# Bias rows of a sparse graph attention: weighted column sums on VectorE, or more matmuls on TensorE

### Which function is being tuned?

```python
q = x @ Wq.T + bq ;  k = key @ Wk.T + bk ;  v = value @ Wv.T + bv      # N = 4096 rows, D = 512
scores = (q @ k.T) / sqrt(N) * adj             # adj: 4096 x 4096, 0/1, few ones a row
scores = where(abs(scores) < 1e-5, -1e9, scores)
y = (softmax(scores) @ v) @ Wm.T + bm
out = layernorm(x + y)                         # everything float32
```

### Which lines change?

The three bias rows are computed by TensorE alone. VectorE no longer sums over chunks. For beta it writes four small columns (bv's chunks in column 126 of a zeroed buffer, `at_beta`), for w and u it spreads each bias chunk over 128 columns (`wide_q`, `wide_k`, eight instructions of 128x128); TensorE multiplies each chunk with its weight chunk and accumulates. beta's matmuls now stand directly behind G and ahead of value unit 0, and bm enters by a matmul with a contraction of one row. ScalarE's wait for `beta_sb` ahead of its first value copy is gone.

```diff
-        sel_beta = sb("sel_beta", [P, P])
-        bm_row = sb("bm_row", [1, D])
+        sel_beta = sb("sel_beta", [1, P])
...
+        bm_row = score[0:1, 0:D]
...
             # TensorE, behind G
+            pe.wait_ge(wide_sb, DC)
+            pe.wait_ge(bm_in, 16)
+            for e in range(DC):
+                nc.tensor.matmul(bank[6][:, :], at_beta[:, e, :], m_right[:, e, :], start=(e == 0), stop=False)
+            nc.tensor.matmul(bank[6][:, :], sel_beta[:, :], bm_row, start=False, stop=False)
             for t in range(3 * DC):
                 value_rows(t)
-                if t == DC:
-                    pe.wait_ge(beta_sb, DC + 1)
-                    nc.tensor.matmul(bank[6][:, :], sel_beta[:, :], beta_sum, start=True, stop=False)
...
             # TensorE, behind M and the bias product
-            pe.wait_ge(w_sum_sb, DC)
-            pe.wait_ge(u_sum_sb, DC)
+            pe.wait_ge(wide_bias_sb, 2 * DC)
             pe.wait_ge(prep_sb, DC + 2)
-            for n, row_sum in enumerate((w_sum, u_sum)):
-                nc.tensor.matmul(bank[n][:, :], ones[:, :], row_sum, start=True, stop=True).then_inc(prep_ps, 1)
+            for n, (w, wide) in enumerate(((w_left, wide_k), (w_right, wide_q))):
+                for e in range(DC):
+                    mm = nc.tensor.matmul(bank[n][:, :], wide[:, e, :], w[:, e, :], start=(e == 0), stop=(e == DC - 1))
+                mm.then_inc(prep_ps, 1)
...
             # ScalarE, in front of the copy of value unit 0
-                if t == 0:
-                    act.wait_ge(beta_sb, DC)
...
             # VectorE, start
+            nc.vector.memset(at_beta, 0.0).then_inc(filled, 1)
...
+            for e in range(DC):
+                nc.vector.tensor_copy(at_beta[:, e, P - 2:P - 1], cst[:, C_B + 2 * DC + e:C_B + 2 * DC + e + 1]
+                                      ).then_inc(wide_sb, 1)
...
-            for e in range(DC):
-                dve.wait_ge(weights2_in[e], 32)
-                add_part(beta_sum, m_right, 2, e, beta_sb)
-            dve.wait_ge(bm_in, 16)
-            dve.wait_ge(beta_sb, DC)
-            nc.vector.tensor_tensor(beta_sum[0:1, :], beta_sum[0:1, :], bm_row[:, :], ALU.add).then_inc(beta_sb, 1)
...
             # VectorE, behind reduce_tile(2)
-                    dve.wait_ge(weights_in, 32)
-                    for e in range(DC):
-                        add_part(w_sum, w_left, 1, e, w_sum_sb)
-                        add_part(u_sum, w_right, 0, e, u_sum_sb)
+                    for wide, n in ((wide_q, 0), (wide_k, 1)):
+                        for e in range(DC):
+                            nc.vector.tensor_scalar(wide[:, e, :], ones[:, :], cst[:, C_B + n * DC + e:C_B + n * DC + e + 1],
+                                                    None, ALU.mult).then_inc(wide_bias_sb, 1)
```

More of the change, by code:

```diff
@@ L138, in build @@
         keyT_flat = keyT[:, :, :].rearrange("p a k -> p (a k)")
-        at_rest = keyT_flat[:, 512:1024].rearrange("p (e k) -> p e k", e=DC)
-        beta_sum = score[:, :]
+        at_beta, at_rest = (keyT_flat[:, i * 512:(i + 1) * 512].rearrange("p (e k) -> p e k", e=DC) for i in range(2))
+        bm_row = score[0:1, 0:D]
         adj_flat = adj_g[:, :, :, :].rearrange("p b c k -> p (b c k)")
-        w_sum, u_sum = (adj_flat[:, i * 512:(i + 1) * 512] for i in range(2))
+        wide_q, wide_k = (adj_flat[:, i * 512:(i + 1) * 512].rearrange("p (e k) -> p e k", e=DC) for i in range(2))
         x_buf = sb("x_buf", [P, XB, D])
@@ L192, in build @@
         bias_dot = sem("bias_dot")
-        beta_sb = sem("beta_sb")
+        wide_sb = sem("wide_sb")
         spare_ps = sem("spare_ps")
         spare_sb = sem("spare_sb")
-        w_sum_sb = sem("w_sum_sb")
-        u_sum_sb = sem("u_sum_sb")
+        wide_bias_sb = sem("wide_bias_sb")
         u_sb = sem("u_sb")
@@ L384, in _ @@
             sp.dma_start(cst[:, :], consts).then_inc(cst_in, 16)
-            sp.dma_start(bm_row[:, :], bm).then_inc(bm_in, 16)
+            sp.dma_start(bm_row, bm).then_inc(bm_in, 16)
             sp.dma_start(w_left, wq.rearrange("(e p) d -> p e d", p=P)).then_inc(weights_in, 16)
@@ L973, in _ @@
             nc.vector.memset(at_rest, 0.0).then_inc(filled, 1)
+            nc.vector.memset(at_beta, 0.0).then_inc(filled, 1)
             nc.vector.memset(sel_beta[:, :], 0.0).then_inc(filled, 1)
-            dve.wait_ge(filled, 6)
+            dve.wait_ge(filled, 7)
             nc.vector.memset(sel_beta[:, P - 2:P - 1], 1.0).then_inc(filled, 1)
+            for e in range(DC):
+                nc.vector.tensor_copy(at_beta[:, e, P - 2:P - 1], cst[:, C_B + 2 * DC + e:C_B + 2 * DC + e + 1]
+                                      ).then_inc(wide_sb, 1)
             nc.vector.tensor_tensor(small[:, 0:DC], cst[:, C_B:C_B + DC], cst[:, C_B + DC:C_B + 2 * DC], ALU.mult
```

### What does the profiler show before the change?

One profiled execution on the slowest core, in us unless ns is written; L12 is line 12 of the kernel. 1 busy time (PEld: TensorE's weight loads), 2 busy tenths in 40 slices (PEclk: granted clock), 3 DMA queues, 4 the chain that ended last, 5 costly groups with the idle time before them and its releaser, 6 DMA issues.

```text
span 478.0 us, 5715 instructions
## 1 busy us (share of the span) xinstructions
PE 442.9 (93%) x1536; PEld 243.6 (51%) x1536; DVE 335.2 (70%) x907; ACT 213.9 (45%) x471; POOL 254.8 (53%) x258
## 2 busy tenths in 40 slices
PE   6999999999997938999999999999999999999872
PEld 2444444444443414665565656555556665656541
DVE  0358554699339922888898889888987988555774
ACT  1233323333332203343754745556545646547585
POOL 3110003000770007778877777777777777777740
PEclk9999999999999968999999999999999999999996
DMA  8999999999999984999999678999996785765753
GB/s 316 372 220 261 288 284 271 190 280 291 253 293 276 252 274 134 239 237 300 269 273 337 194 227 254 236 319 325 280 339 184 213 277 164 227 186 174 232 160 114
DMA packets 42037, 119.74 MB, mean 250 GB/s; under 512 B 7109, under 2 KB 11973, under 8 KB 40978
## 3 DMA queue, kind: packets, MB, share of 16 engines
q0 software_dynamic: 19008, 70.59, 59.1%
q1 hardware_dynamic: 15842, 28.92, 17.0%
q10 hardware_dynamic: 7152, 19.83, 11.2%
HBM read 140.62 MB, written 17.83 MB: 331 GB/s over the span
## 4 chain that ended last, share of the span: by engine, by line
PE 43%; DVE 15%; DMA 14%; POOL 11%; issue 9%; ACT 7%; DVEq 0%; POOLq 0%; ACTq 0%
PE bank L543 19%; PE bank L552 8%; DMA big<-xT 5%; DMA key_g<-key,index 5%; POOL key_g L432 4%; PE bank L586 3%; PE bank L665 3%; POOL adj_g L454 3%; POOL v_g L443 3%; PE bank L685 3%; PE bank L598 3%; DMA big<-adj_tiles 3%; DVE y_buf L1212 2%; PE bank L645 2%; ACT L891 2%
## 5 line engine op out<-in xcount | busy, mean ns | idle before, releaser
L552 PE MATMUL bank<-big,M 128*128 128x456 f32 x288 | 124.5, 559 | 9.7 <-DMA big<-xT 9.7
L543 PE MATMUL bank<-y_buf,big 128*128 128x512 f32 x256 | 111.3, 594 | 0.7 <-ACT y_buf L821 0.7
L443 POOL DMA_INDIRECT v_g<-table,index x72 | 76.7, 1065 | 36.8 <-issue 19.5
L432 POOL DMA_INDIRECT key_g<-key,index x72 | 74.5, 1035 | 30.8 <-issue 21.0
L454 POOL DMA_INDIRECT adj_g<-adj_cols,index x72 | 75.8, 1053 | 22.0 <-issue 19.8
L423 POOL DMA_DIRECT2D big<-adj_tiles x36 | 20.6, 573 | 115.7 <-PE bank L543 60.6
L543 PEld LDWEIGHTS bank<-y_buf,big 128*128 128x128 f32 x256 | 48.2, 190 | 60.3 <-issue 58.8
L1003 DVE TENSOR_TENSOR big<-big 128x1824 bf16<-128x1824 bf16 x36 | 39.6, 1101 | 49.3 <-DMA big<-adj_tiles 49.1
L552 PEld LDWEIGHTS bank<-big,M 128*128 128x128 f32 x288 | 50.7, 194 | 42.4 <-issue 40.3
L665 PE MATMUL bank<-keyT,qT 128*114 128x256 f32 x288 | 68.5, 381 | 0.8 <-ACT keyT L861 0.5
L685 PE MATMUL bank<-v_g,probT 128*114 128x512 f32 x140 | 65.8, 592 | 0.0
(11 more groups left out here) (117 smaller groups left out, 523.9 us busy)
## 6 DMA issues: line engine op xcount, KB each, us to landing
big<-adj_tiles POOLq DMA_DIRECT2D x36, 912.0 KB, 10.8
x_buf<-x SPq DMA_DIRECT2D x36, 256.0 KB, 6.3
out<-y_buf SPq DMA_DIRECT2D x35, 256.0 KB, 4.3
big<-valueT ACTq DMA_DIRECT2D x8, 1024.0 KB, 10.4
big<-xT SPq DMA_DIRECT2D x7, 912.0 KB, 9.9
table<-qT ACTq DMA_DIRECT2D x5, 1024.0 KB, 24.7
table<-y_buf ACTq DMA_DIRECT2D x3, 1024.0 KB, 23.9
big<-xT ACTq DMA_DIRECT2D x2, 912.0 KB, 21.3
```

Of the source, the lines that this page charges most:

```text
L432: pool.indirect_dma_start(key_g[:, b, c, :], None, key, bass.IndirectOffsetOnAxis(index[:, t, c:c + 1], 0), bounds_check=N - 1, oob_is_err ...
L443: pool.indirect_dma_start(v_g[:, b, c, :], None, table, bass.IndirectOffsetOnAxis(index[:, t, c:c + 1], 0), bounds_check=N - 1, oob_is_err ...
L543: mm = nc.tensor.matmul(bank[4 + t % 2][:, :], col_buf[nb % 2][:, d, k * P:(k + 1) * P], G[:, d, :], start=(d == 0), stop=(d == DC - 1))
L552: mm = nc.tensor.matmul(ps[:, 0:QR], M[:, d, a * P:(a + 1) * P], col_buf[nb % 2][:, d, 0:QR], start=(d == 0), stop=(d == DC - 1))
```

### What were the times without the change?

| what | value |
|---|---|
| median of 3 runs | 479.92 us |
| the profiled execution, its own time | 479.92 us |
| its span in the profile | 478.0 us |
| TensorE busy | 442.9 us, 93% |
| VectorE busy | 335.2 us, 70% |
| GpSimd busy | 254.8 us, 53% |
| ScalarE busy | 213.9 us, 45% |
| bytes moved by DMA | 119.74 MB |

### Did it help?

Change in run time: +1.6%.

The changed kernel takes 487.02 us in the median of 4 runs (486.71 to 488.02), the kernel before 479.49 us on the same chips (478.45 to 480.06). The ratio is 1.0165, with a 95% interval of 1.014 to 1.0188: 7.5 us slower, where +6.3 us and 486.2 us were forecast. The ratios in this document leave out executions that took over 1.5% more than the fastest of their kernel, two each of `tiles_ahead` and `ahead_sp`; the medians are over all. Two profiles of the same kernel differ by 2 to 3 us at single points, so small differences between single profiles say nothing.

What follows compares the result with a forecast made beforehand. Bound: TensorE's own work up to 150 us, then the xT transfer its progress starts. TensorE's +7.78 us became +6.5 at the value units' end and +6.3 at the loop: 479.9 + 6.3 = 486.2 us, range 482.5 to 488.6.

Steps and rivals of the forecast that it cites:

- TensorE's added time: Preparation: the extra beta, w and u matmuls add +7.78 us on TensorE from about 79 us on.
- The one-row matmul: Beta's matmul with a one-row contraction, behind G: costs as much as a full one, 0.858 us.
- VectorE's relief worth nothing: Preparation: the 3 to 4 us saved on VectorE gain nothing, as later reductions wait for adjacency tiles.
- GpSimd's +5.1: End of the lists: GpSimd's first gather starts +5.1 us later, at 124.0.
- xT issued at 156.4, landed at 182.3: End of preparation: the second xT block is issued +6.5 us later, at 156.4, and lands at about 182.3.
- that leaves the DMA engines 5.7 to 6.6 us behind: DMA idle time around tiles 10 to 12 leaves this lag at the full stretch's start, kept until xT lands.
- The loop starts between +5.1 and +7.8: Start of the loop over tiles: +6.3 us later, between GpSimd's lag of +5.1 and TensorE's of +7.8.
- The clock: Fifth projection, after the xT wait: TensorE's clock is still down, at 0.50, the lower level of 1.2 GHz.
- The shift passes through: Loop over tiles: no edit touches it, so its late start of +6.3 us reaches the end unchanged.
- Rival 1: All of the delay passes on, or more: +7.8 us and up, 487.7 to 489; chance 0.21.
- Rival 2: The xT wait hides the delay, xT landing at 176 as before: 479.9 or at most 1.5 us more; chance 0.12.
- rival 3: xT takes under about 18 us through less queue sharing, so TensorE does not wait: 475.1 us; chance 0.05.

Runs made afterwards that it cites:

- tiles_ahead: Kernel before the change, with adjacency tiles 16 and 17 issued ahead of the first gathers and tile 18 ahead of the third: 0.9894, 476.49 us against 480.15.
- ahead_sp: Kernel before the change, with tiles 16 and 17 ahead of the first gathers and the second xT block issued on SP's queue: 0.9896, 476.02 us.
- pe_only: Kernel before the change, with its three bias matmuls each issued four times and all sums left on VectorE: 1.0158, 488.34 us against 481.15.
- beta_only: Only beta's five matmuls behind G, w and u still summed on VectorE, against the kernel before: 1.0087, 484.82 us against 481.15.
- the repeat: The changed kernel measured once more, as yardstick for later variants, against the kernel before: 1.0179, 488.06 us.
- both halves: Two runs against the kernel before: only beta's matmuls changed (1.0087, 484.82 us), and only those of w and u changed (1.0126, 487.02 us).
- wu_only: Only the eight matmuls of w and u, beta still summed on VectorE, against the kernel before: 1.0126, 487.02 us against 481.15.
- early_all: The changed kernel with adjacency tiles 10 to 15 all released earlier; ratio to the kernel before 1.0162, the changed kernel beside it 1.0179.

### Why was the prediction right, and where it was not?

- *TensorE's added time.* Right: value unit 0 at 24.16 (forecast 24.19), w and u at 79.34 (79.5), the first of the second lists 6.8 us later than before (6.5). `pe_only` shows that it is a sufficient cause.
- *The one-row matmul.* A little low: from its start in the chain at 23.18 to value unit 0 at 24.23 it takes 1.05 us, where I took 0.858. "The weight loads lie beside the matmuls" failed at this one (see the last section). The Trainium skill says that a single matmul with a contraction of 32 takes as long as one of 128 ("TensorE: Matmul & The Clock Gate", section "Why this matters for your kernels"); with one row, 1.05 us beside 0.86, the trace agrees that a short contraction saves nothing.
- *VectorE's relief worth nothing.* Right as far as the runs can tell: the eight new instructions take 1.65 us instead of the forecast 1.5, and no gain stands out of some 2.5 us of noise.
- *GpSimd's +5.1.* Right: the first gather at 124.12 (124.0), tile 17 issued at 135.12 (135.0). It took 14.45 us to land, not 12.82, so a wait of 0.23 us was left where I had none.
- *xT issued at 156.4, landed at 182.3.* Issued at 156.76; awaited until 180.53 in one execution and 183.12 in another. The forecast lies between them, but its reasoning is not borne out. The step "that leaves the DMA engines 5.7 to 6.6 us behind" charged the idle time at 80 to 100 us, where `beta_only` has no such idle time and its xT lands as long after its issue (26.3 us) as before (26.1). The 25.92 us of the earlier trace rows added to the issue at 156.4 would have given the same 182.3; that the two sums agree is luck.
- *The loop starts between +5.1 and +7.8.* TensorE entered it at +3.8 in one execution, outside these bounds, and at +6.8 in the other; GpSimd at +6.2 and +6.8. GpSimd's way into the loop, by the last table store, is not in the prediction, though it waited 15.17 us for that store in the kernel before.
- *The clock.* 0.51 in the stretch 180 to 185 us; the fifth projection took 5.49 us (5.86 in the second execution), 6.19 before. Right.
- *"The shift passes through" the loop.* This step failed. It put the loop's own part at nothing. In the first profiled execution TensorE's lag of 3.8 us becomes 3.3 at the output of tiles 1 to 8, about 5 from tile 9 and 6.1 to 6.3 from tile 20 on; in the second it is 6.2 to 6.8 up to tile 18 and 8.1 at the end. Measured from the later of the two engines' starts, the loop adds -0.2 and about +1 us in these two, and -0.7 to +3.5 over all variants. The waits for key gathers grow on the way (1.55 us at tile 9 of the first, where it was 0.19). The median is +7.5 against +6.3, and +8.5 in the repeat: inside the range, with this term mis-sized by 1 to 2 us.
- *Rival 1* (+7.8 and up, "the loop falls into a slightly worse rhythm") is nearer to the runs in its reason than my forecast. Rival 2 is refuted by xT, which was awaited until 180.5 and later, and by both halves; rival 3, which needed under about 18 us for xT, by the more than 23 us that it took in every variant of this schedule, on SP's queue too.

### What carries over to other kernels?

An engine without gaps in the stretch where others wait is the wrong place for work that a waiting engine does for nothing: ten more float32 matmuls of 0.86 us cost 7.5 us, and the 8.35 us wait behind them hid only 0.8 to 2.5 us of it, because the awaited transfer was issued by the delayed engine's progress. Where a wait is for a transfer, ask whether its issue moves with the delay before calling it slack, and when you test an idle stretch of the DMA engines, check that the idle time is gone and not moved: releasing early tiles earlier only moved it and gave nothing, while moving late tiles ahead of the gathers filled another such stretch, and that kernel was about 1% faster. A loop with several engines close to its pace doesn't carry a delay through unchanged, so a forecast through it needs a margin.

### What did the runs show of the hardware that was not expected?

- Inside the loop the granted clock fell to 0.50 at waits for a key gather of 2.10 us (`beta_only`) and 2.78 us (`wu_only`), and the lag grew by 4.0 and 4.5 us, more than the wait itself. It did not fall at one of 2.42 us at the same tile (`pe_only`), nor at one of 2.62 us in `early_all` (333.60 us), which then fell at one of 2.10 us later on (353.29). So the length of the wait does not decide it alone; what does was not isolated.
- A float32 matmul of 512 columns with one row of contraction took 1.05 us to the start of the next, where one with 128 rows takes 0.86. Its weight load does not lie beside the matmul in front: it starts together with its own matmul, at 23.11 us, and so does the load of the 128 rows behind it, at 24.16. PEld had then stood for 0.76 us, where it stands for 0.24 between the loads before. The timeline of PEld in the changed kernel:

```profile
22.16 0.19 PEld L591 LDWEIGHTS bank<-qT,keyT 128*128 128x128 f32 x1 [0.24 <-issue]
23.11 0.29 PEld L592 LDWEIGHTS bank<-score,sel_beta 1*128 1x128 f32 x2 [0.76 <-issue]
24.16 0.30 PEld L541 LDWEIGHTS bank<-y_buf,big 128*128 128x128 f32 x2 [0.76 <-issue]
```

Why these two loads come late was not tested.
